# A two-layer vision tower on eight cores: experts on gathered slots, layer 1 mixed straight into turned outputs, layer 0 mixed two heads at a time

## The chip, the cores and the metric

The kernel runs on the 8 cores of one Trainium2 chip. Every core does the same program on four of the 32 images; there is no traffic between cores. The time is that of the slowest core, in microseconds of device time. All matmuls of full fp32 operands show in the trace as two MATMUL instructions for one call; those of fp32r or bf16 operands as one.

## What is computed

Sizes: 32 images of 37 tokens (36 patches of 16x16x3 and a class token), width 256, 16 heads, 8 experts. The computation is four blocks, each followed by a layer norm of the sum with its input:

```python
h = tokens(x)                                   # patches @ W.T + b, class token, position
h = norm(h + attn0(h))                          # 16 heads of 16, causal, softmax
h = norm(h + experts(h))                        # top 2 of 8, at most 14 rows an expert (CAP) per image
h = norm(h + attn1(h))                          # 16 heads of 64, causal, softmax
h = norm(h + ffn1(h))                           # relu(g)**2 * u; activations to 8 bits, weights to -1, 0, 1

# experts
top_vals, top_idx = top_k(x @ Wr.T, 2);  w = softmax(top_vals)
pos = how many earlier (token, choice) pairs of this image chose the same expert;  keep = pos < 14
out[t] = sum over the two choices: w * (x[t] @ We[expert])  where kept, else 0
```

## The kernel before

One core holds four images as two pairs (`g` = 0, 1); an image of a pair (`a` = 0, 1) has its 37 tokens in partitions 0 to 36 or 64 to 100, so that tiles over tokens have 101 rows (GT). The program is written out by hand: each engine has its list of calls, and all waits are semaphores; no scheduler moves anything. `FILLINGS` names, in TensorE's order, which of the 8 PSUM banks each result takes, and `claim` waits until the bank's last holder has been read.

Layer 0's attention computes scores once as they are (`scores0(b, 0)`, for the row maximum) and once turned (`scores0(b, 1)`), subtracts the maximum in PSUM (`row_max` on VectorE, `max_flip`, `keep_nmax`, `less_max`), and takes the exponential on ScalarE into `pt`, keys in partitions. `mix0(g)` multiplies `pt` with the values, one head and one image a call: 37 rows, 64 columns of weights, 17 moving columns, of which the 17th is a one and gives the row sum. `residual0`, `out0_flip` and `out0` project, VectorE takes the norm's statistics, GpSimd adds epsilon and takes the power -1/2 (`deviation`), and `standardise` writes `h1`.

The experts are computed for all 101 rows of a pair and all 8 experts: `experts(g, u)` does two experts in six matmuls of 512 columns, three products of fp32r halves (hi x hi, hi x lo, lo x hi) for two blocks of the depth. ScalarE makes the hi halves of `we`, `v1w` and `o1w`, GpSimd the lo halves (`weight_lo`, 128x1024 at a time). VectorE finds the two experts of a token (`choose_top` to `choose_both`), TensorE counts earlier choices (`places`), and VectorE adds the eight gated outputs one after another (`add_expert`), ahead of norm 1.

Layer 1 projects queries and keys (`project1`, eight calls, kept by ScalarE, which between them also rounds the feed-forward weights in `ternary_round`; VectorE clips them in `ternary_keep`), values in three products (`values1`), and mixes into rows: `mix1(g, j)` gives 65 columns a head, `normalise1` divides by the last of them, `out1_flip` turns the result by TensorE, ScalarE and VectorE split it into hi and lo (`keep_o1t_hi`, `o1t_low`), and `out1` is three products again. After norm 2 comes the quantised feed-forward part, which the change leaves as it is but for bank numbers.

All loads are issued by SyncE in one queue. Two of them wait: `ff_raw[1]` and `ff_raw[2]` lie in the space of the raw expert weights and are loaded when `we_lo_ready` says that these are read.

## Time and profile before

| | |
|---|---|
| median of 3 runs | 128.44 us (127.87 to 130.06) |
| profiled execution | 128.2 us; span of its slowest core (5) 126.3 us |
| spans of the eight cores | 120.6 to 126.3 us |
| busy in the span of core 5 | TensorE 97.9 us, VectorE 64.7, ScalarE 44.2, GpSimd 31.7 |
| mean granted TensorE clock, core 5 | 0.853 |
| moved by DMA | 12.38 MB |

The profile is that of the slowest core. The 1.9 us between its span and the execution's time is start and end. "Issue" as the cause of a wait means that the profile shows nothing that was waited for. PEld is the loading of a matmul's weights, which runs beside matmuls. The granted clock is told in parts of 2.4 GHz; it has two levels, 1.2 and 2.4.

### The profile page before, as it was taken

To read this page: it belongs to the slowest core of one execution; us is meant where nothing else is said; L and a number is where in the kernel's file an instruction comes from. 1 tells how busy PE (TensorE), PEld (TensorE's weight loads), DVE (VectorE), ACT (ScalarE), POOL (GpSimd) and SP (SyncE) were. 2 spreads that over 40 slices of the span, in tenths; PEclk is the share of its full clock that TensorE was granted. 3 is DMA by queue.
4 is the path that set the end of the run, shared out by engine and by line. 5 is a ranking of instruction groups with operands and counts; after the bars stand their busy time and mean duration, and the time that the engine had idled before them with its cause. 6 is when DMAs were issued, how large, how long until landed. Compare 5 with 4: busy or idle time off the path is not lost.

```text
span 126.3 us, 2774 instructions; the slowest of 8 cores (120.6 to 126.3 us)
## 1 busy us (share of the span) xinstructions
PE 97.9 (77%) x1134; PEld 74.9 (59%) x1134; DVE 64.7 (51%) x167; ACT 44.2 (35%) x76; POOL 31.7 (25%) x51
## 2 busy tenths in 40 slices
PE   6863992779998498724999597999999796699730
PEld 6752971239995174503777496887667795344520
DVE  0004340221121579999858770273346436879981
ACT  4000440042015201369339886157411201278200
POOL 6000033000002499644120300003900002730031
PEclk9999998555555558997699959999999999999995
DMA  4989999970000027399500000000000000000002
GB/s 125 204 210 372 285 283 359 340 283 8 0 0 0 0 36 296 130 272 389 213 0 0 0 0 3 5 5 0 5 0 0 5 0 0 0 5 5 0 0 83
DMA packets 3693, 12.38 MB, mean 98 GB/s; under 512 B 352, under 2 KB 1504, under 8 KB 3040
## 3 DMA queue, kind: packets, MB, share of 16 engines
q1 hardware_dynamic: 3680, 12.20, 29.8%
q8 instruction: 9, 0.15, 0.4%
q14 instruction: 4, 0.03, 0.1%
HBM read 11.94 MB, written 0.26 MB: 97 GB/s over the span
## 4 chain that ended last, share of the span: by engine, by line
PE 56%; DVE 18%; issue 9%; DMA 7%; ACT 5%; POOL 2%; SPq 1%; POOLq 1%; DVEq 0%
PE psum L362 51%; DMA cst<-in_consts 7%; DVE gap L996 4%; PE psum L372 3%; DVE chosen L1009 2%; SPq L332 1%; DVE nmax_t L933 1%; DVE hmax L1099 1%; DVE we_lo L983 1%; ACT space_vo L824 1%; PE psum L465 1%; ACT we_hi L750 1%; DVE h L964 1%; ACT space_xw L750 1%; POOL rstd L1300 1%
## 5 line engine op out<-in xcount | busy, mean ns | idle before, releaser
L1306 POOL TENSOR_TENSOR we_lo<-space_we,we_hi 128x1024 fp32r<-128x1024 f32 x4 | 9.3, 2358 | 15.2 <-ACT we_hi L750 15.2
L1298 POOL TENSOR_SCALAR var_eps<-mv 101x1 f32<-101x1 f32 x8 | 1.7, 218 | 44.9 <-DVE mv L959 40.8
L362 PE MATMUL psum<-h2t,space_qk 128*128 128x148 f32 x64 | 10.6, 328 | 0.5 <-ACT h2t L750 0.5
L362 PEld LDWEIGHTS psum<-h2t,space_qk 128*128 128x128 f32 x64 | 9.9, 220 | 1.2 <-issue 0.7
L362 PE MATMUL psum<-space_xw 64*37 64x37 f32 (+1 forms) x280 | 7.3, 208 | 2.7 <-DMA space_xw<-in_xw 1.8
L362 PEld LDWEIGHTS psum<-space_xw 64*37 64x37 f32 (+1 forms) x280 | 5.9, 118 | 4.5 <-DMA space_xw<-in_xw 2.5
L944 DVE RECIPROCAL rsum<-psum 101x4 f32<-101x4 f32 (+1 forms) x10 | 1.9, 194 | 12.8 <-PE psum L362 12.7
L1306 POOL TENSOR_TENSOR o1w_lo<-space_vo,o1w_hi 128x1024 fp32r<-128x1024 f32 x2 | 4.7, 2373 | 14.7 <-ACT o1w_hi L750 14.7
L362 PE MATMUL psum<-we_hi,h1t_hi 128*101 128x512 f32 x16 | 7.9, 491 | 0.0
L362 PEld LDWEIGHTS psum<-v,pt 37*64 37x64 f32 x128 | 7.0, 222 | 1.2 <-issue 1.2
L933 DVE TENSOR_TENSOR nmax_t<-psum,cst 64x592 f32<-64x592 f32 x4 | 3.1, 766 | 8.9 <-PE psum L465 8.9
L362 PE MATMUL psum<-we_lo,h1t_hi 128*101 128x512 f32 x16 | 7.4, 462 | 0.0
L362 PE MATMUL psum<-we_hi,h1t_lo 128*101 128x512 f32 x16 | 7.2, 453 | 0.0
L362 PE MATMUL psum<-v,pt 37*64 37x17 f32 x128 | 7.2, 266 | 0.0
L926 DVE TENSOR_REDUCE nmax<-psum 101x16 f32<-101x592 f32 x4 | 3.0, 772 | 7.5 <-PE psum L362 7.5
L362 PE MATMUL psum<-o1w_hi,we_hi 128*101 128x256 f32 x16 | 4.7, 296 | 2.1 <-DVE we_lo L983 2.1
L768 ACT ACTIVATE pt<-psum 101x592 f32<-101x592 f32 x4 | 2.7, 679 | 9.6 <-PE psum L362 9.5
L750 ACT ACTIVATE space_xw<-psum 128x296 f32<-128x296 f32 x8 | 3.3, 416 | 6.3 <-PE psum L362 6.3
L1168 DVE TENSOR_SCALAR cst<-cst 128x36 f32<-128x36 f32 x2 | 0.5, 238 | 9.9 <-DMA cst<-in_consts 9.9
L1306 POOL TENSOR_TENSOR v1w_lo<-space_vo,v1w_hi 128x1024 fp32r<-128x1024 f32 x2 | 4.7, 2372 | 3.1 <-ACT v1w_hi L750 3.1
L750 ACT ACTIVATE we_hi<-psum 128x404 fp32r<-128x404 f32 x4 | 1.9, 506 | 9.6 <-PE psum L372 9.6
L362 PEld LDWEIGHTS psum<-space_w,pt 37*64 37x64 f32 x128 | 4.1, 134 | 1.8 <-issue 1.6
(173 smaller groups left out, 236.5 us busy)
## 6 DMA issues: line engine op xcount, KB each, us to landing
space_we<-in_we SPq DMA_DIRECT2D x4, 512.0 KB, 11.0
space_qk<-in_qk1w SPq DMA_DIRECT2D x2, 1024.0 KB, 13.9
space_vo<-in_v1w SPq DMA_DIRECT2D x1, 1024.0 KB, 14.9
space_xw<-in_wg SPq DMA_DIRECT2D x1, 1024.0 KB, 16.1
space_we<-in_wu SPq DMA_DIRECT2D x1, 1024.0 KB, 5.0
space_we<-in_wd SPq DMA_DIRECT2D x1, 1024.0 KB, 7.3
space_vo<-in_o1w SPq DMA_DIRECT2D x1, 1024.0 KB, 11.4
space_xw<-in_xw SPq DMA_DIRECT2D x2, 404.0 KB, 4.4
```

The source lines that it names most:

```text
L332: sp.dma_start(xw_t[:, c, :], xw[:, c, :]).then_inc(w_in[f"xw{i}"], 16)
L362: return nc.tensor.matmul(o, l, r, start=first, stop=last)
L372: last = nc.tensor.transpose(ps[0:size, i * step:i * step + GT], src[:, i * size:(i + 1) * size], (ident if id_ is None else id_)[0:GT, 0:GT])
L750: return nc.scalar.activation(o, i, ACT.Copy, scale=scale)
L768: nc.scalar.activation(pt[:, 2 * b:2 * b + 2, :, 0:S], half_banks(f"st{layer}", b), ACT.Exp).then_inc(drained[f"st{layer}"], 1)
L926: nc.vector.tensor_reduce(nmax[b][:, 0:64].rearrange("p (z x) -> p z x", z=2)[:, :, 0:4 * PAIRS], half_banks(f"s{layer}", b), AX.X, ALU.ma ...
L933: nc.vector.tensor_tensor(nmax_t[b][:, :, :, :], x.unsqueeze(2).to_broadcast([64, IMG, 4 * PAIRS, S]), pick_f[0:64].unsqueeze(1).unsqueeze ...
L944: nc.vector.reciprocal(rs, ps[:, :, width]).then_inc(rsum_ready[layer], 1)
L996: nc.vector.tensor_tensor(gap[g][:, :], top[g][:, 1:2], top[g][:, 0:1], ALU.subtract).then_inc(gap_ready, 1)
L1009: nc.vector.tensor_tensor(chosen[g][:, :], first[g][:, :], second[g][:, :], ALU.add).then_inc(chosen_ready, 1)
L1298: nc.gpsimd.tensor_scalar(var_eps[g][:, i:i + 1], mv[g][:, i, 1:2], EPS, None, ALU.add).then_inc(ln_shift[i], 1)
L1306: nc.gpsimd.tensor_tensor(parts[1][:, c], raw[:, c], parts[0][:, c].bitcast(F32), ALU.subtract).then_inc(lo_ready, 1)
```

## The change

Three parts, with what they bring along.

- **Experts.** The count matrix and a table of slot numbers are shifted so that `is_equal` of the count against 14 numbers gives, for each token and expert, a one-hot row of its slot (`slots`). `dispatch` multiplies h1 with it: the result `xs` is the gathered input, turned, 14 columns for each expert and image, padded to 64 per expert. `experts(n)` now multiplies each expert's 64 slots with its raw fp32 weights, the expert z of a couple in PSUM partitions 64z to 64z + 63. `combine` multiplies the results with the one-hot rows times the gates (`spread_gates`, turned by `spread_flip`), on top of the residual that `residual_moe` has put into the same bank. The eight `add_expert` per pair, the hi and lo halves of `we` and `h1t`, and GpSimd's `weight_lo` are gone; `v1w`'s lo half moves to VectorE, beside layer 0's mix. Fillers `keep_warm` stand ahead of the two `residual_moe` (4 each) and after `embed` (6).
- **Layer 1.** The row maximum is joined by the logarithm of the row sum, so that the turned exponentials are already probabilities: `less_rows`, `exp1`, `row_sum`, `log1`, `take_log` come between `row_max` and `max_flip`. `mix1(b)` takes `pt` as the moving operand and the values as weights and so writes outputs with head dimensions in partitions; `normalise1`, `out1_flip` and the hi and lo halves of this output and of `o1w` are gone, and `out1` is one fp32 product.
- **Layer 0.** `v0` is laid out so that both images' halves of all 101 partitions hold values, zero where they don't belong; `mix0` does two heads in one call of 101 rows and 34 moving columns. `values0` computes 64 columns of weights and 128 moving ones a call. `residual0` moves between `max_flip` and `less_max`.
- Epsilon is added on VectorE (`shifted`), not on GpSimd. Every raw weight has a space of its own and no load waits.

```diff
-            for j in range(4):
-                c = slice(1024 * j, 1024 * j + 1024)
-                sp.dma_start(we_raw[:, c], we[:, c]).then_inc(w_in[f"we{j}"], 16)
             sp.dma_start(o0w_t, o0w).then_inc(w_in["o0"], 16)
             sp.dma_start(v1w_raw, v1w).then_inc(w_in["v1"], 16)
...
-            sp.wait_ge(we_lo_ready, 2)
-            sp.dma_start(ff_raw[1], wu).then_inc(w_in["up"], 16)
...
+                for i in range(IMAGES):
+                    for k in range(KD):
+                        for t in range(KD):
+                            last = mm(ps[side(t, SLOT), i * 128:(i + 1) * 128], h0t[:, k, i * SLOT:(i + 1) * SLOT],
+                                      v0w_t[:, k, t * 128:(t + 1) * 128], k == 0, k == KD - 1)
...
-                    for a in range(IMG):
-                        last = mm(ps[side(a, SLOT), h * (D0 + 1):(h + 1) * (D0 + 1)], pt[side(a), j, x, :], v0[side(a), g, h, :])
+                    for a in range(IMG):
+                        i = IMG * g + a
+                        last = mm(ps[side(a, SLOT), n * w:(n + 1) * w], pt[:, j, 2 * i + par, :], v0[0:GT, i, n, :])
...
+            def residual_moe(g, warm):
+                ps = claim(pe, "acc", g)
+                keep_warm(warm, ps)
                 for k in range(KD):
+                    mm(ps[0:GT, k * 128:(k + 1) * 128], h1t[g][:, k, :], ident, k == 0, False)
+            def dispatch():
...
+                    for k in range(KD):
+                        for a in range(IMG):
+                            last = mm(xs_ps(g, a)[:, k], h1[g][side(a), k * 128:(k + 1) * 128], slot_of[g][side(a), :, :])
+            def experts(n):
...
+                for u in (2 * n, 2 * n + 1):
+                    pe.wait_ge(w_in[f"we{u}"], 16)
+                    for k in range(KD):
+                        for z in range(2):
+                            last = mm(ps[64 * z:64 * z + 64, u % 2 * D:(u % 2 + 1) * D], xs[:, k, 2 * u + z, :],
+                                      we_t[:, u, k, z * D:(z + 1) * D], k == 0, k == KD - 1)
+            def combine(g):
+                pe.wait_ge(drained["gt"], g + 1)
+                pe.wait_ge(drained["ye"], 2)
+                for u in range(E // 2):
+                    last = mm(bank_of("acc", g)[0:GT, 0:D], spread_t[g][:, u, :], ys[:, u, :], False, u == E // 2 - 1)
...
+                        for z in range(2):
+                            for a in range(IMG):
+                                c = (4 * g + i) * S
+                                last = mm(psum[64 * z:64 * z + 64, BANKS_OF["ot1", b][a], c:c + S],
+                                          v1[g][side(a), D1 * (8 * b + i + 4 * z):D1 * (8 * b + i + 4 * z + 1)], pt[side(a), 2 * b + z, 4 * g + i, 0:S])
...
-                    last = mm_parts(ps[0:GT, 0:D], o1t_hi[g][:, k, :], o1t_lo[g][:, k, :], o1w_hi[:, k, :], o1w_lo[:, k, :],
-                                    False, k == KO - 1)
+                    last = mm(ps[0:GT, 0:D], o1t[:, g, k, 0:GT], o1w_t[:, k, :], False, k == KO - 1)
...
+            def exp1(b):
+                act.wait_ge(drained["s1"], b + 1)
+                nc.scalar.activation(p1[b][:, :, :, :], p1[b][:, :, :, :], ACT.Exp).then_inc(p1_exp, 1)
+            def log1(b):
+                act.wait_ge(psum1_ready, b + 1)
+                nc.scalar.activation(lse1[b][:, :, :], psum1[b][:, :, :], ACT.Ln).then_inc(lse1_ready, 1)
...
+            def less_rows(b):
+                dve.wait_ge(nmax_ready, b + 1)
+                nc.vector.tensor_tensor(p1[b][:, :, :, :], half_banks("s1", b), nmax_of(b).unsqueeze(3).to_broadcast([GT, 2, 4 * PAIRS, S]),
+                                        ALU.add).then_inc(drained["s1"], 1)
+            def row_sum(b):
+                dve.wait_ge(p1_exp, b + 1)
+                nc.vector.tensor_reduce(psum1[b][:, :, :], p1[b][:, :, :, :], AX.X, ALU.add).then_inc(psum1_ready, 1)
+            def take_log(b):
+                dve.wait_ge(lse1_ready, b + 1)
+                nc.vector.tensor_tensor(nmax_of(b), nmax_of(b), lse1[b][:, :, :], ALU.subtract).then_inc(less_lse, 1)
...
+                nc.vector.tensor_tensor(slot_of[g][:, :, :], bank_of("place", g)[0:GT, 0:E].unsqueeze(2).to_broadcast([GT, E, CAP]),
+                                        place_of.unsqueeze(1).to_broadcast([GT, E, CAP]), ALU.is_equal).then_inc(drained["place"], 1)
```

Of the order, three places matter. On TensorE, from the routing on, before (`we_hi` and `we_lo` are the halves of the expert weights, `h_1` is the second pair's h1, `chosen` the chosen experts):

```order
L372 MATMUL psum<-cst,h_1 128x101 x2
L362 MATMUL psum<-cst,h1t 101x8 x2
L362 MATMUL psum<-we_hi,h1t_hi 101x512
L362 MATMUL psum<-we_lo,h1t_hi 101x512
L362 MATMUL psum<-we_hi,h1t_lo 101x512
L362 MATMUL psum<-we_hi,h1t_hi 101x512
L362 MATMUL psum<-we_lo,h1t_hi 101x512
L362 MATMUL psum<-we_hi,h1t_lo 101x512
L362 MATMUL psum<-chosen,before_b 101x8
L362 MATMUL psum<-we_hi,h1t_hi 101x512
```

and now, the same place:

```order
L370 MATMUL psum<-ones_b 128x512 x4
L370 MATMUL psum<-cst,h1t 101x128 x2
L370 MATMUL psum<-ones_b 128x512 x4
L370 MATMUL psum<-cst,h1t 101x128 x2
L370 MATMUL psum<-chosen,before_b 101x8 x2
L370 MATMUL psum<-slot_of,h_0 128x112 x4
L370 MATMUL psum<-slot_of,h_1 128x112 x4
L370 MATMUL psum<-we_raw,xs 64x256 x8
L380 MATMUL psum<-cst,spread 128x101 x8
L370 MATMUL psum<-we_raw,xs 64x256 x8
L370 MATMUL psum<-wabs,ones 128x1 x2
L370 MATMUL psum<-ys,spread_t 101x256 x8
```

The expert matmuls no longer run ahead of the routing's result: they stand behind the counts, the gathering and its copies. On ScalarE in layer 1, before (`space_xw` are queries and keys, `space_w` the values, `we_hi` at the end the hi half of the turned outputs):

```order
L750 ACTIVATE space_xw<-psum 128x296 x4
L768 ACTIVATE pt<-psum 101x16x37
L750 ACTIVATE space_xw<-psum 128x296
L750 ACTIVATE o1w_hi<-space_vo 128x1024 x2
L750 ACTIVATE space_w<-psum 101x512
L768 ACTIVATE pt<-psum 101x16x37
L750 ACTIVATE space_w<-psum 101x512
L750 ACTIVATE we_hi<-psum 128x404 x4
```

and now:

```order
L838 ACT_TABLE_LOAD
L838 ACTIVATE lse_0<-psum_0 101x16
L780 ACTIVATE space_xw<-psum 128x296 x3
L801 ACT_TABLE_LOAD
L801 ACTIVATE pt<-psum 101x16x37
L834 ACTIVATE p_1<-p_1 101x592
L780 ACTIVATE space_w<-psum 101x512 x2
L838 ACT_TABLE_LOAD
L838 ACTIVATE lse_1<-psum_1 101x16
L780 ACTIVATE o1t<-psum 128x2x4x37
L801 ACT_TABLE_LOAD
L801 ACTIVATE pt<-psum 101x16x37
```

Four table loads have come in, each ahead of the activation that switches between logarithm and exponential. On TensorE at the end of layer 1, now (`space_w` the values, `space_vo` the output weights; the 48 matmuls `o1w_hi,we_hi` and their like, and the turns of `o_0` and `o_1` between them, are gone):

```order
L370 MATMUL psum<-pt,space_w 64x37 x32
L370 MATMUL psum<-h_0,cst 101x256
L475 MATMUL psum<-cst,nmax 128x101
L370 MATMUL psum<-space_vo,o1t 101x256 x4
L370 MATMUL psum<-nmax_t,ones 37x296 x4
L370 MATMUL psum<-h_1,cst 101x256
L370 MATMUL psum<-space_vo,o1t 101x256 x4
L370 MATMUL psum<-pt,space_w 64x37 x32
L370 MATMUL psum<-space_vo,o1t 101x256 x8
```

The second half's maximum is flipped only behind the first half's mix.

## Rows read from the trace of the kernel before

**Rows 1.** Spans and mean granted clock of two of the cores.
```profile
core 0: 120.8 us, clock 0.878
core 5: 126.3 us, clock 0.853
```

**Rows 2.** The page: the chain that ended last, by engine.
```profile
PE 56%; DVE 18%; issue 9%; DMA 7%; ACT 5%; POOL 2%; SPq 1%; POOLq 1%; DVEq 0%
```

**Rows 3.** Timeline of core 5: start, us, engine, line, operation, [idle before]; layer 0's attention.
```profile
14.46 1.89 PE L362 MATMUL psum<-space_w,h0t 128*101 128x256 f32 x8
...
21.50 1.24 PE L362 MATMUL psum<-q_of,k 32*37 32x74 f32 x39 [2.38 <-issue]
...
27.55 3.60 PE L362 MATMUL psum<-v,pt 37*64 37x17 f32 x64
...
31.07 1.18 PE L362 MATMUL psum<-cst,h0t 128*101 128x128 f32 x4
...
32.18 3.60 PE L362 MATMUL psum<-v,pt 37*64 37x17 f32 x64
...
44.19 0.82 PE L362 MATMUL psum<-cst,h1t 128*101 128x8 f32 x4 [0.52 <-ACT h1t L750]
```

**Rows 4.** Busy time of the engines by stretch, core 5; PEclk is the sixth number.
```profile
27.00:38.00 11.00, 11.00 (x149) 9.85 (x142) 1.36 (x4) 1.95 (x3) 0.00 (x0) 0.50 0.08 29
...
57.00:62.00 5.00, 3.54 (x9) 2.55 (x10) 4.93 (x14) 4.06 (x8) 1.29 (x1) 0.66 0.94 368
```

**Rows 5.** Timeline of core 5: routing and experts.
```profile
43.49 7.00 POOL L1306 TENSOR_TENSOR we_lo<-space_we,we_hi 128x1024 fp32r<-128x1024 f32 x3
...
45.56 4.95 DVE L996 TENSOR_TENSOR gap<-top 101x1 f32<-101x1 f32 x1
...
56.05 2.26 DVE L1009 TENSOR_TENSOR chosen<-first,second 101x8 bf16<-101x8 f32 x1
...
58.46 0.18 PE L362 MATMUL psum<-chosen,before_b 101*101 101x8 bf16 x1 [4.00 <-DVE chosen L1009]
...
65.60 2.38 ACT L820 ACTIVATE space_xw<-space_xw,magic_t,winv 128x1024 f32<-128x1024 f32 x2
...
71.73 5.95 PE L362 MATMUL psum<-h2t,space_qk 128*128 128x148 f32 x32 [0.52 <-ACT h2t L750]
```

**Rows 6.** Timeline of core 5: rows that price a matmul or a weight load at the full clock.
```profile
78.61 0.68 PEld L362 LDWEIGHTS psum<-space_xw 64*37 64x37 f32 x64 [0.96 <-ACT space_xw L750]
...
99.44 0.78 PEld L372 LDWEIGHTS psum<-cst,o 101*128 101x128 f32 x8
...
113.78 1.89 PE L362 MATMUL psum<-ones_b 128*128 128x512 bf16 x8
```

**Rows 7.** Timeline of core 5: layer 1, and the first table load.
```profile
0.73 1.28 ACT L839 ACT_TABLE_LOAD   x1 [0.73 <-PEq L1438]
...
83.57 1.21 DVE L1156 TENSOR_SCALAR wq<-space_we 128x2048 bf16<-128x2048 f32 x1
...
84.58 0.68 ACT L768 ACTIVATE pt<-psum 101x592 f32<-101x592 f32 x1 [0.25 <-PE psum L362]
84.81 0.69 DVE L1158 TENSOR_SCALAR wq<-wq 128x2048 bf16<-128x2048 bf16 x1
...
87.07 0.77 DVE L926 TENSOR_REDUCE nmax<-psum 101x16 f32<-101x592 f32 x1 [1.57 <-PE psum L362]
...
90.34 1.15 PE L362 MATMUL psum<-space_w,pt 37*64 37x65 f32 x32
...
103.00 0.43 DVE L956 BATCH_NORM_STATS2 stats<-psum 101x6 f32<-101x256 f32 x1 [1.29 <-PE psum L362]
...
105.79 0.48 DVE L1065 TENSOR_SCALAR acc<-psum,mv 101x256 f32<-101x256 f32 x1
...
108.97 1.90 PE L362 MATMUL psum<-wq,xqt 128*101 128x512 bf16 x8 [0.51 <-issue]
```

**Rows 8.** A piece of the chain that ended last: 24 of `out1`'s matmuls.
```profile
101.28 3.09 PE psum L362 x24
```

576 lines of the change are left out of this document (277 added, 299 removed), and 15 rows, old and new, of the table FILLINGS.

## The prediction

> **What bounds the kernel now.** I looked at the cores first: one of them, core 5, takes 126.3 us where core 0 takes 120.8, on a slightly lower mean clock [rows 1]. It sets the time, so all times below are its own; the execution took 128.2 us for a span of 126.3, and lies 0.2 below the median of 128.44, so that a sum made against it needs no correction. Then the chain that ended last: TensorE holds 56% and VectorE 18% [rows 2], so it is a chain through both and not one full engine. Read in order of time, the timeline gives four stretches, and I take each for itself.
>
> Up to 35.8 us comes layer 0's attention. TensorE stands still for 2.38 us ahead of 21.50 with no cause shown; this is what core 0 lacks, and most of why core 5 is last [rows 3]. From 27 to 38 us TensorE is busy all the time at a granted clock of 0.50, that is at 1.2 GHz [rows 4]: two mixes of 3.60 us and a residual of 1.1 us [rows 3]. From 44.19, where the routing starts, to 71.73, where layer 1's projections start, is the expert stage, 27.5 us [rows 3, 5]. Here VectorE is the one to watch: a subtraction of one column takes 4.95 us, from 45.56 to 50.51, and GpSimd's lo halves run from 43.49 to 50.49; the sum `chosen` takes 2.26 us and TensorE waits 4.00 us for it [rows 5]. VectorE's small operations don't compute that long, they are held while GpSimd works on large tiles in SBUF. The Trainium skill, page "SBUF — State Buffer", on the shared port pair, says that the two engines lock it for a whole instruction; by that rule, the trace agrees, and the sum is the same with or without it. From 71.73 to 108.97, where the feed-forward part starts, is layer 1's attention, 37.2 us, and the last 17.3 us are the feed-forward part, which hardly changes [rows 5, 7].
>
> **Layer 0.** `mix0` goes from 32 to 16 calls a pair, that is from 64 to 32 instructions of 3.60/64 = 0.056 us at the half clock. What sets the 0.056? At the full clock eight loads of 128 fp32 columns of weights take 0.78 us [rows 6], 0.098 each; 64 columns at the half clock are again 0.098, and two tiles in different rows side by side give 0.049. So the mix is bound by loading weights, two at a time. Now the tiles have all 101 rows and differ only in their columns of the array. No row of this trace has such a pair. If they still load two at a time, a pair costs 32 x 0.056 = 1.8 us and 3.6 us go; if they take turns, nothing goes. The nearest row is layer 1's scores: 64 loads of 37 columns in 0.68 us [rows 6], 0.0106 each, where two at a time by rows alone would give 0.098 x 37/128/2 = 0.014 and four at a time 0.007. It lies between, on the side where columns overlap too, and I take the gain of 3.6. The residual of 1.1 us moves into the wait of `less_max` for VectorE's copy of 0.8 us, at both halves, and costs nothing more than 0.1 there. `values0` moves the same 2048 columns in twice the calls, 1.89 us now [rows 3] if column halves overlap, 3.5 if not, of which the copies of q and k hide 0.2. `shifted` puts 0.2 us on VectorE for each norm and takes 0.3 from GpSimd. With the order flip, flip, out, out I get the first h1 0.8 us earlier after the mix, and both routings behind the second flip: 0.1 lost. The lo half of `v1w` is now VectorE's, two passes near 1.2 us beside the mix, where VectorE did 0.7; it ends about 30.6, ahead of the mix's end. Sum of layer 0: 3.6 + 1.1 + 0.7 = **5.4 us gained**.
>
> **The expert stage**, with the routing's start at 0. Two routings 0.9. VectorE's choice takes 1.3 us a pair without the stalls, so it is ready at 3.0. TensorE fills with two times four fillers of 0.21 us at the full, 0.43 at the half clock (eight take 1.89 at the full one [rows 6]) and 0.5 or 0.9 of residual; it starts at half, and I let it rise in the middle: 4.8. Here the fillers cost 1.8 us. Counts, one-hot and gathering: 1.8, to 6.6. Two copies on each of two engines 0.8, to 7.4. `experts`: 32 instructions of 256 moving fp32 columns, 1.89/8 = 0.22 us each [rows 3], 7.0 us in turn and 3.5 if the halves overlap; with them eight turns of 0.1. I take 3.5 + 0.8, to 11.7. The last copy 0.7, `combine` 16 x 0.22 = 3.5, to 15.9. Between the pairs nothing waits but the norm: statistics, power, standardise 2.4 for the first pair, but it starts after the first 1.8 of `combine`, so the turned h2 of pair 0 is kept at 17.1. From here ScalarE decides: keeping it 0.7, three roundings of 1.2 (two take 2.38 [rows 5]), the first values 0.6, and the keeping of pair 1 0.4, to 22.3. Queries start at 22.3 where they started at 27.5. **5.2 us gained**, of which I strike 0.9 for some dozen hand-overs counted at nothing: 4.3. The stage loses 8 x 0.43 us of `add_expert` and the held VectorE, and gets a chain that runs through all engines in turn instead. The clock hides in it: all TensorE terms are at 2.4 GHz from 4.8 on. Before, after a wait of 4.00 us, TensorE had a granted clock of 0.66 in 57 to 62 us [rows 4, 5]; the waits now are under 1 us each.
>
> **Layer 1**, with the queries' start at 0. The scores of the first half come at 5.4, since ScalarE keeps four blocks with three roundings between them (6.9 before in this core, at the half clock in part). Then a new chain: maximum 0.77 [rows 7], `less_rows` as long, exponential 0.68 [rows 7], sum 0.77, logarithm. Ahead of the logarithm stands a table load of 1.28 us [rows 7]; four of them came in. For the first half it is all hidden: ready at 10.8, and the second half's scores keep TensorE until 12.7. In the second half it is bare. VectorE first clips the third weight, 1.21 + 0.69 [rows 7], to 15.8; maximum, `less_rows` to 17.5, exponential 18.1, and ScalarE, held until then, keeps two blocks of values (1.2) beside the sum, loads the table (1.28), takes the logarithm: 20.7. Copies of the first mix's output to 21.4. TensorE, ready at 19.4, waits 2 us. `out1` half of pair 0 1.75, `less_max`, residual, half of pair 1 1.8, to 26.0; second mix 1.1, copies 0.6, 27.7; the two last halves 1.8 each: pair 0's sum is full at 29.5, pair 1's at 31.3. Prices: `mix1` is 64 instructions a half instead of 4 x 32 in all at 1.15 us a group [rows 7], four tiles at a time instead of two, 2.0 us for both instead of 4.6. `out1` is 32 instructions of 0.22, 7.0 us, instead of 48 at 3.09/24 = 0.13 [rows 8], 6.2: it gets dearer by 0.8. Before, pair 0's sum was full at 102.95, 31.3 after the queries' start, and the centring waited until 105.79 behind VectorE's lo halves [rows 7]. That wait of 2.2 us goes; the feed-forward part starts 4.4 us after pair 0's sum, at 34.0 instead of 37.2. **3.2 us gained.**
>
> One sentence apart on the loads: the Trainium skill, page "ScalarE: Activation LUTs", section on table sets, budgets 2.7 us for a switch; with it the bare load in the second half would cost 1.4 more and the sum would end 1.4 later, but the row says 1.28. The same section names one set with both functions, by which no load at all would be needed in between; the instruction list has four, so this is not how the program is built.
>
> **Loads by DMA.** Nothing waits in SyncE's queue any more, and 12 MB run through in one go, at the 330 GB/s of the start until about 40 us; first uses lie behind that for all but the early ones, whose order is kept. Against it: the 2.38 us of TensorE came while the queue was full [rows 3], and the queue is now full for longer. I leave the one stall in, and bound a second one by 0 and 2.4.
>
> Sum: 128.2 - 5.4 - 4.3 - 3.2 = 115.3, plus 0.7 for one third of a second stall: **116 us**.
>
> **The rivals.** *Weights of column halves load in turn (17%).* `mix0` stays at 3.6 us a pair: 116 + 3.6 = 119.6. For it: no row shows two tiles of the same rows overlapping alone. Against it: the 0.0106 us above [rows 6]. The Trainium skill, page "TensorE: Matmul & The Clock Gate", section on packing small matmuls, says that a weight load overlaps with running matmuls only where the row groups differ; its rule makes this case. *The clock stays at 1.2 GHz through the expert stage (13%).* Gathering, experts, turns and combining double, 0.9 + 3.5 + 0.8 + 3.5 less what VectorE's copies hide, and the fillers 0.9: between 3 and 9, taken as 6: 122. For it: layer 0's mix was busy without a gap and stayed at 0.50 [rows 4]. Against it: the fillers are dense. *The column halves of the array take turns in everything (5%), the case that ends slower.* `values0` +1.5, `mix0` +3.6; and experts go from 0.11 to 0.22 us an instruction at the full and 0.44 at the half clock, 32 x 0.33 = 10.6: 131.7. It turns slower than before from 0.33 us an expert instruction on, (128.2 - 116 - 5.1)/32 = 0.22 above 0.11. Against it: the scores again, whose four tiles take 0.011 us each. *TensorE's instructions stall a second time (8%)*: 118.4 to 120. *Better than forecast (7%)*: no stall on any core, the clock high from the mix on: 112. *The forecast (50%)*: 113.5 to 118.5.
>
> **How the numbers follow.** The likeliest is the sum, 116. From 111.5 to 123.5 lie the forecast, the first rival, most of the second and both small ones. A measurement of this kernel tells about 2%, 2.6 us, from no change. Faster than 125.9: all but the third rival and the tail of the second and of mixtures, 0.88; within 2% 0.07; slower 0.05.
>
> **What would show each step.** Right, if: `mix0` is two groups of 32 instructions of about 1.8 us; no VectorE operation of one or eight columns is longer than 0.3 us; from the first routing to the first query matmul are 23 us; VectorE's `row_max` of the second half stands behind the clip, and TensorE waits about 2 us ahead of the second `max_flip`; four table loads of 1.3 us; 34 us of layer 1. Wrong, if: the granted clock from gathering to combining is 0.5; `experts` takes 0.2 us an instruction; TensorE shows more waits of "issue" ahead of 40 us; or a chain I take as hidden, ScalarE's queue in layer 1 above all, comes out on top.

## The result

| | kernel before | changed kernel |
|---|---|---|
| median of the runs | 128.38 us (127.87 to 130.06, 6 runs) | 117.65 us (117.00 to 118.03, 6 runs) |
| profiled execution: time, span of the slowest core | 128.2, 126.3 us (core 5) | 117.28, 115.2 us (core 4) |
| ratio | | 0.9152, 95% interval 0.9108 to 0.9196 |

The kernel became 8.5% faster: 117.65 us where 116 were forecast. Ratios with an interval leave out executions in which one die ran at a lower clock than the other; where too few others were left for one, the ratio of the medians over all executions stands, without an interval.

Spans and clocks of the changed kernel, as in [rows 1]:

```profile
core 4: 115.2 us, clock 0.888
core 5: 110.3 us, clock 0.931
```

and two lines of its page: the chain that ended last by engine, against [rows 2], and TensorE's granted clock in 40 slices of 2.9 us.

```profile
PEclk9999999975595579999589999999859996799996
...
PE 53%; DVE 17%; ACT 11%; DMA 6%; issue 6%; POOL 1%; SPq 1%; POOLq 1%; DVEq 0%
```

ScalarE's share of the chain has doubled, GpSimd's has halved, and the clock falls in five places ahead of the end. To see what that costs I cut every core's timeline at five marks: first query matmul of layer 0, first mix, first routing matmul, first query matmul of layer 1, first gate_up matmul. The stages in us, as the mean over the cores (in brackets lowest and highest):

| kernel | to mix | mix to routing | expert stage | layer 1 | feed-forward |
|---|---|---|---|---|---|
| before | 13.3 (11.5-15.2) | 15.9 (15.4-16.6) | 27.0 (26.7-27.5) | 36.1 (35.6-37.2) | 17.4 (17.4-17.5) |
| changed | 11.5 (11.4-11.9) | 10.9 (9.4-11.5) | 26.3 (23.8-27.7) | 34.9 (33.9-36.0) | 17.6 (17.2-18.7) |

Of the slowest cores, core 5 before and core 4 after, the first mark lies 0.9 us sooner, and the stages differ by -3.7, -5.2, -1.0, -1.5 and +1.3 us: 11.1 together, which is the whole difference of the spans.

The stage times here and below come from one profiled execution of each kernel. The expert stage was 26.3 us on average in the changed kernel, and 26.4 and 27.4 us in two of the experiments whose edits touch only layer 1. So a difference of 1 us between two such averages shows little by itself.

**Layer 0.** Timeline of core 4 of the changed kernel (columns as in [rows 3], whose lines these answer):

```profile
13.66 1.97 PE L370 MATMUL psum<-space_w,h0t 128*64 128x128 f32 x32
...
19.47 0.60 PE L370 MATMUL psum<-cst,h0t 128*101 128x128 f32 x4
20.49 0.70 PE L370 MATMUL psum<-nmax_t,ones 32*37 32x296 f32 x8 [0.42 <-DVE nmax_t L1005]
...
22.93 0.66 PE L370 MATMUL psum<-v,pt 101*64 101x34 f32 x16
...
25.03 1.93 PE L370 MATMUL psum<-v,pt 101*64 101x34 f32 x32 [0.57 <-issue]
```

`values0` with four times the instructions takes 1.97 us where it took 1.89; a pair of `mix0` takes 1.93 where it took 3.60, both at a granted clock of 0.50; the residual fits into the wait for the turned maximum. No stall like the 2.38 us of [rows 3] is left on any core; cores 4 and 6 have a shorter one, of 0.57 and 0.58 us, ahead of the second pair's mix.

**The expert stage.** The same core, TensorE and VectorE; the rows against [rows 5]:

```profile
35.46 0.17 DVE L1075 CAST top_atf<-top_at 101x2 f32<-101x2 uint32 x1
35.71 1.87 PE L370 MATMUL psum<-ones_b 128*128 128x512 bf16 x4
...
37.53 0.17 DVE L1084 TENSOR_TENSOR chosen<-first,second 101x8 bf16<-101x8 f32 x1
38.23 1.91 PE L370 MATMUL psum<-ones_b 128*128 128x512 bf16 x4
39.93 1.06 PE L370 MATMUL psum<-cst,h1t 128*101 128x128 f32 x4
40.79 0.30 PE L370 MATMUL psum<-chosen,before_b 101*101 101x8 bf16 x2
...
43.46 1.95 PE L370 MATMUL psum<-we_raw,xs 128*64 128x256 f32 x16 [0.83 <-issue]
...
49.02 3.67 PE L370 MATMUL psum<-ys,spread_t 128*101 128x256 f32 x16 [0.35 <-DVE ys L1056]
...
55.29 0.72 PE L370 MATMUL psum<-v1w_hi,h2t_hi 128*101 128x512 f32 x1 [1.47 <-POOL h2t_lo L1348]
```

VectorE's choice is ready at 37.70, and nothing of it is held any more. TensorE gets to it at 40.79: its eight fillers, 1.89 us for all eight in [rows 6], take 1.87 and 1.91 us for four each. From 43.46 on it runs at full speed, 16 expert instructions in 1.95 us. Then it waits 1.47 us for the tokens: for ScalarE's two copies of them, and last for GpSimd's low part. Two windows, busy time of each engine and the granted clock (the sixth number):

```profile
36.00:40.00 4.00, 4.00 (x13) 2.21 (x12) 1.25 (x10) 0.22 (x2) 0.00 (x0) 0.50 0.87 357
...
56.00:60.00 4.00, 4.00 (x16) 2.86 (x15) 0.30 (x1) 2.41 (x3) 0.00 (x0) 0.67 0.00 0
```

The clock is at its lower level, 1.2 GHz, through the fillers, and again for most of the values that follow the wait.

**Layer 1**, the same core, all engines, against [rows 7]:

```profile
74.56 1.21 DVE L1222 TENSOR_SCALAR wq<-ff_raw 128x2048 bf16<-128x2048 f32 x1
...
78.62 1.19 ACT L780 ACTIVATE space_w<-psum 101x512 f32<-101x512 f32 x2
...
79.83 1.28 ACT L838 ACT_TABLE_LOAD   x1
81.61 0.31 PE L475 MATMUL psum<-cst,nmax 101*128 101x101 f32 x1 [0.75 <-DVE nmax L999]
82.07 3.29 PE L370 MATMUL psum<-space_vo,o1t 128*101 128x256 f32 x8 [0.16 <-DVE o1t L1060]
...
86.72 1.89 PE L370 MATMUL psum<-space_vo,o1t 128*101 128x256 f32 x8
88.55 1.14 PE L370 MATMUL psum<-pt,space_w 37*64 37x37 f32 x64
```

The second half's logarithm has its table load bare, as forecast. Behind TensorE's wait the first eight `out1` instructions take 3.29 us, the next eight 1.89. In cores 0, 1, 4 and 7 layer 1 takes 35.6 to 36.0 us, in the other four 33.9 to 34.3. The wait alone doesn't decide it: core 2 waits longer and keeps its clock.

```profile
81.56 0.30 PE L475 MATMUL psum<-cst,nmax 101*128 101x101 f32 x1 [0.91 <-DVE nmax L999]
82.03 1.94 PE L370 MATMUL psum<-space_vo,o1t 128*101 128x256 f32 x8 [0.16 <-DVE o1t L1060]
```

### The profile page after: what moved, and what is told of

Same layout as the page of the kernel before. It is cut to its first block, busy times and chain, and to the rows that moved or that the text cites. A ratio compares the mean times of both kernels' runs of the same rounds, so it can differ in the third digit from the quotient of the medians.

```text
span 115.2 us, 2671 instructions; the slowest of 8 cores (110.3 to 115.2 us)
## 1 busy us (share of the span) xinstructions
PE 92.6 (80%) x1108; PEld 67.3 (58%) x1108; DVE 52.1 (45%) x151; ACT 45.7 (40%) x79; POOL 13.9 (12%) x41
## 4 chain that ended last, share of the span: by engine, by line
PE 53%; DVE 17%; ACT 11%; DMA 6%; issue 6%; POOL 1%; SPq 1%; POOLq 1%; DVEq 0%
PE psum L370 49%; DMA cst<-in_consts 6%; PE psum L380 3%; ACT ff_raw L876 3%; DVE nmax_t L1005 2%; SPq L345 1%; ACT space_xw L780 1%; DVE stats L1018 1%; ACT space_w L780 1%; ACT L838 1%; DVE hmax L1164 1%; DVE space_vo L1160 1%; DVE wq L1222 1%; POOL rstd L1342 1%; DVE h L1033 1%
## 5 line engine op out<-in xcount | busy, mean ns | idle before, releaser
L1342 POOL TENSOR_TENSOR rstd<-var_eps,mhalf 101x1 f32<-101x1 f32 x8 | 4.5, 561 | 81.8 <-DVE var_eps L1028 55.7
L370 PE MATMUL psum<-ones_b 128*128 128x512 bf16 x30 | 9.5, 445 | 0.0
L370 PE MATMUL psum<-space_vo,o1t 128*101 128x256 f32 x32 | 8.9, 433 | 0.8 <-DVE o1t L1060 0.8
L370 PEld LDWEIGHTS psum<-space_vo,o1t 128*101 128x101 f32 x32 | 5.8, 186 | 2.8 <-DVE o1t L1060 0.7
L876 ACT ACTIVATE ff_raw<-ff_raw,magic_t,winv 128x1024 f32<-128x1024 f32 x6 | 7.3, 1244 | 0.0
L870 ACT ACTIVATE wq<-ff_raw 128x1024 bf16<-128x1024 f32 x6 | 6.3, 1058 | 0.0
L370 PE MATMUL psum<-wq,xqt 128*101 128x512 bf16 x16 | 5.3, 489 | 0.8 <-issue 0.8
L370 PE MATMUL psum<-v1w_hi,h2t_hi 128*101 128x512 f32 x8 | 4.0, 503 | 1.5 <-POOL h2t_lo L1348 1.5
L370 PE MATMUL psum<-we_raw,xs 128*64 128x256 f32 x32 | 3.9, 384 | 0.8 <-issue 0.8
L370 PE MATMUL psum<-ones_b,few_ones 128*32 128x64 bf16 x72 | 3.6, 230 | 1.1 <-DVE ones_b L1227 1.1
## 6 DMA issues: line engine op xcount, KB each, us to landing
space_qk<-in_qk1w SPq DMA_DIRECT2D x2, 1024.0 KB, 22.1
ff_raw<-in_wg SPq DMA_DIRECT2D x1, 1024.0 KB, 17.1
ff_raw<-in_wu SPq DMA_DIRECT2D x1, 1024.0 KB, 22.1
```

The source lines that it names most:

```text
L370: return nc.tensor.matmul(o, l, r, start=first, stop=last)
L870: nc.scalar.activation(wq[:, i, c], ff_raw[i][:, c], ACT.Abs, accum_out=wabs[:, 2 * i + half:2 * i + half + 1]).then_inc(wabs_ready, 1)
L876: nc.scalar.activation(x, x, ACT.Identity, scale=winv[:, i:i + 1], bias=magic_t[:, :]).then_inc(wround, 1)
L1342: nc.gpsimd.tensor_tensor(rstd[g][:, i:i + 1], var_eps[g][:, i:i + 1], mhalf[0:GT, :], ALU.pow).then_inc(ln_rstd[i], 1)
```

## The experiments

Each edit is made to the changed kernel. Times are medians over all executions; the kernel before, on the same chip, took 128.06 us beside the first four, 128.12 beside the next four, 129.59 beside the next three and 128.22 beside the last.

**First four: one suspected cost each.** The fillers ahead of the counts taken out:

```diff
-            residual_moe(0, 4)
-            residual_moe(1, 4)
+            residual_moe(0, 0)
+            residual_moe(1, 0)
```

> The changed kernel without the eight fillers ahead of the two residuals of the experts (the last step of each pair's routing). Theory A (the fillers delay the counts): on the slowest core the choice of experts was ready at 37.7 us and the counts began at 40.8, so up to 3.1 us of the expert stage go, ratio to the kernel before 0.89 against 0.915. Theory B (the fillers hold the clock up for what follows): the granted clock stays at 1.2 GHz until the values of layer 1; gathering, experts, turns and combination double, 1.0 + 1.8 + 0.5 + 1.8 + 1.8 us on the chain, 6.9 less 3.1 are 3.8 us lost, ratio 0.945.

Measured: 117.56 us, ratio 0.9163 (0.9057 to 0.927); expert stage 26.3 us (26.0 to 26.6), layer 1 34.4. Core 6:

```profile
41.45 2.05 PE L370 MATMUL psum<-slot_of,h 37*128 37x112 f32 x16
44.33 3.68 PE L370 MATMUL psum<-we_raw,xs 128*64 128x256 f32 x16 [0.83 <-issue]
```

Without fillers TensorE comes to the counts in time, but gathers in 2.05 us where it took 1.17, and 16 expert instructions take 3.68 where they took 1.95. What is saved on fillers is lost on a clock still at 1.2 GHz (granted clock 0.50 from 41.4 to 48 us). Both ways come to 26.3: each theory named a real cost, and neither gave the time.

Column halves of the array not alternated, in `mix0` (all eight calls of one image, then the other's) and `experts`:

```diff
-                for n in range(HP):
...
-                    for a in range(IMG):
+                for a in range(IMG):
+                    for n in range(HP):
...
-                    for k in range(KD):
-                        for z in range(2):
+                    for z in range(2):
+                        for k in range(KD):
```

> The same work and results, but neighbouring matmuls of the mix of layer 0 and of the experts use the same 64 columns of the array: the loop over the column half is the outer one. Theory A (loads and matmuls of different column halves overlap, which is why an expert instruction of 256 columns took 0.12 us): experts' groups of 16 go from 1.95 to about 3.7 us, mix groups of 32 double, in all 3.5 + 2 to 3.5 us, ratio near 0.96. Theory B (no overlap by columns, the instructions are that short anyway): no change, 0.915.

Measured: 118.99 us, ratio of the medians 0.929. From mix to routing 12.3 us where it was 10.9. At a granted clock of 1.00, core 7 here, and then core 2 of the changed kernel:

```profile
24.72 2.83 PE L370 MATMUL psum<-v,pt 101*64 101x34 f32 x56 [0.21 <-ACT pt L801]
```

```profile
24.13 1.59 PE L370 MATMUL psum<-v,pt 101*64 101x34 f32 x48 [0.21 <-ACT pt L801]
```

That is 0.051 us an instruction in turn and 0.033 alternating: in the mix the halves overlap, and the order of the calls decides it, though by a factor of 1.5 and not of 2. The 0.051 is what a load of 64 columns comes to by [rows 6], half of 0.098. `experts` doesn't care: 1.97 and 2.00 us for 16 instructions, as before the edit, where theory A had 3.7. There each half still got only two calls in a row. Whether that is why, or whether an instruction with 64 columns of weights is that short in any order (theory B), no run shows.

The logarithm replaced by a copy, so that no table is loaded around it; layer 1's attention weights are then wrong:

```diff
-                nc.scalar.activation(lse1[b][:, :, :], psum1[b][:, :, :], ACT.Ln).then_inc(lse1_ready, 1)
+                nc.scalar.activation(lse1[b][:, :, :], psum1[b][:, :, :], ACT.Copy).then_inc(lse1_ready, 1)
```

> Leaves out the logarithm: the row sum is copied in its place, so the probabilities of layer 1 are wrong, and ScalarE needs one table for the whole kernel. Theory A (one of the four table loads lies bare, ahead of the second logarithm): 1.3 us less, ratio 0.905. Theory B (they are all hidden): 0.915. Theory C (two or more lie bare, or the wait behind them costs the clock of layer 1's output as well): 2.5 to 3 us less, 0.895.

Measured: 116.24 us, ratio of the medians 0.908. Layer 1 takes 32.6 us in all eight cores: 1.3 less than the 33.9 of three cores that kept their clock, so one table load is what is bare (theory A), and with the wait gone no core loses its clock in `out1`. But six cores now lose it in the feed-forward part, 18.6 to 19.1 us instead of 17.2: part of the gain is given back there.

Three 128 x 1024 subtractions on GpSimd, with a result that nobody reads, put back into the routing:

```diff
             deviation(1, 0)
+            for j in range(3):
...
+                nc.gpsimd.tensor_tensor(unused[:, :], we_raw[:, 1024 * j:1024 * j + 1024], we_raw[:, 3072:4096], ALU.subtract).then_inc(unused_done, 1)
```

> The changed kernel with three of GpSimd's 128x1024 subtractions put back where they stood before, behind the first norm; nothing reads their result. Theory A (GpSimd's large operations hold VectorE's small ones): one operation of one column takes 4 to 5 us again, the choice of experts is ready near 43.5 instead of 37.7 us, the counts begin 3 us later, ratio 0.935 to 0.94. Theory B (the long operation had another cause, such as a fetch of instructions): no change, 0.915.

Measured: 119.83 us, ratio 0.9414 (0.9312 to 0.9516); the expert stage takes 29.5 us (29.0 to 30.4). GpSimd and VectorE in core 2:

```profile
32.85 7.33 POOL L1396 TENSOR_TENSOR unused<-we_raw 128x1024 f32<-128x1024 f32 x3
...
35.37 2.34 DVE L1077 CAST top_atf<-top_at 101x2 f32<-101x2 uint32 x1
37.75 0.23 DVE L1081 TENSOR_SCALAR first<-cst,top_atf 101x8 f32<-101x8 f32 x1
37.89 2.32 DVE L1082 TENSOR_SCALAR second<-cst,top_atf 101x8 f32<-101x8 f32 x1
```

Two elements a row take 2.34 us, until the subtraction that runs beside them ends; `first`, which comes just between two, takes 0.23. So the stalls of [rows 5] were GpSimd's doing. Moving its work away was worth 3.2 us of the expert stage by this, and 2.2 of the kernel's median. The Trainium skill, page "SBUF — State Buffer", section "SBUF: two separate sides", calls the shared port pair an exclusive lock, which one of the two engines has "for the whole instruction"; that agrees with these rows, where the held operations end with the subtraction.

**Next four: the clock, and the order.** Four fillers in the wait of 1.66 us ahead of the flips of the first h1:

```diff
+            keep_warm(4, banks[6])
             h1_flip(0)
```

> Edit: TensorE gets four more 128x512 bf16 filler matmuls in the wait ahead of the flips of the first normalised tokens (1.66 us of waiting at 31.6 in the changed kernel). Nothing else changes. Theory A (the expert stage missed its forecast because the eight fillers ahead of the counts ran at half the clock, 0.43 to 0.47 us each): the clock is up again by the time of those eight, they take 0.23 us each, the counts start when the choice of pair 1 is ready and not 2.5 us later, and the expert stage (first routing matmul to first query matmul, 26.3 us on average over the cores) is 1.5 to 2.5 us shorter; the kernel 115.2 to 116.2 us. Theory B (TensorE's order of waits, not its clock, sets the stage): the stage stays within 0.5 us of 26.3 and the kernel within 117 to 118 us; if the four fillers outlast the wait at the half clock, the routing starts 0.2 us later.

Measured: 117.24 us, ratio of the medians 0.915, no different; but the expert stage is 24.4 us on average, between 22.1 and 27.0. In cores 3 and 4, the two of 22.1 us, the clock stays up from the fillers on. Core 3:

```profile
31.36 1.91 PE L370 MATMUL psum<-ones_b 128*128 128x512 bf16 x4
...
35.31 1.02 PE L370 MATMUL psum<-ones_b 128*128 128x512 bf16 x4
...
37.91 0.22 PE L370 MATMUL psum<-chosen,before_b 101*101 101x8 bf16 x2
...
52.35 0.45 PE L370 MATMUL psum<-v1w_hi,h2t_hi 128*101 128x512 f32 x1 [1.47 <-POOL h2t_lo L1349]
...
56.43 4.27 PE L370 MATMUL psum<-h2t,space_qk 128*128 128x148 f32 x32 [0.52 <-ACT h2t L781]
```

Theory A is right for those cores. In core 2 (27.0 us) part of the fillers, half of the experts and most of the values still ran at 1.2 GHz, and cores 3 and 4 lost 1.6 us again in layer 1 (35.6 us against 33.9 to 34.1 in cores 2, 6 and 7). The cores that ended last, 0 and 1, had an expert stage of 23.7 us, but took 37.8 and 38.0 in layer 1 and 18.5 in the feed-forward part, at a mean granted clock of 0.854, lower than in any core of the changed kernel. The slowest core sets the time, so the kernel gained nothing.

Fillers ahead of pair 0's values:

```diff
+            keep_warm(4, banks[7])
             h2_flip(0)
+            keep_warm(6, banks[5])
             values1(0, 0)
```

> Edit: four filler matmuls ahead of the flips of the first expert output (after the sums) and six ahead of layer 1's value products of pair 0, where TensorE waits 0.44 and 1.47 us in the changed kernel and then runs the first eight products at half the clock (0.43 us apart against 0.23). Theory A (the clock fell for want of work in these two waits): the twelve products take 2.8 us and not 4.4, so that the second flip and the queries start about 1.5 us sooner, unless ScalarE is then late with its copies (it was forecast as the bound there); expert stage 25 to 26 us, kernel 116 to 117 us. Theory B (the clock falls here for a reason other than idle TensorE): the products stay at 4.4 us, and the fillers add what they outlast the waits by, up to 1 us: 117.5 to 118.5 us.

Measured: 117.53 us, ratio of the medians 0.917; expert stage 25.8 (25.2 to 26.5), layer 1 34.1 in all cores (33.9 to 34.4). The twelve products now take 2.8 us in cores 0, 4 and 7, as theory A had them, with a wait of 0.2 for 1.47. But the stage is shorter by only 0.5 us on average, which is no more than such averages differ by anyway, and the same holds for the 0.8 of layer 1; the median shows nothing. The slowest core, 7, had started 1.3 to 1.7 us later than the others, since it waited for a load:

```profile
13.56 0.65 PE L370 MATMUL psum<-h0t,space_w 128*128 128x148 f32 x3 [1.53 <-DMA space_w<-in_qk0w]
```

and it lost its clock in the feed-forward part.

Only the order in layer 1:

```diff
             keep_nmax(1, 0)
-            ternary_keep(2)
...
             keep_nmax(1, 1)
+            ternary_keep(2)
...
             max_flip(1, 1)
+            less_max(1, 1)
             out1(0, 0, 4)
-            less_max(1, 1)
```

> Edit: only the order in layer 1. VectorE's two passes over the third ternary weight (1.21 and 0.69 us) move from ahead of the second half's maximum to behind its turned maximum; TensorE adds the second half's turned maximum ahead of the first half's output products and not behind four of them. Theory A (the chain maximum, exponential, sum, logarithm, turned maximum of the second half sets the stage): layer 1 (first query matmul to first gate_up matmul) is 1.5 to 2.5 us shorter than 34.9 us on average, and where the clock fell to 1.2 GHz in the output products (2 of 5 cores or so) the fall costs less, because those products no longer stand ahead of the mix: kernel 115 to 116.3 us. Theory B (ScalarE's queue of copies, exponentials and two table loads sets it): the logarithm starts no sooner, the stage is 0 to 0.7 us shorter, kernel 117 to 117.7 us.

Measured: 121.49 us, ratio of the medians 0.948, above the changed kernel's 117.65 by 3%; layer 1 takes 37.2 us (36.0 to 38.1), the feed-forward part 18.8. Core 5, ScalarE and TensorE:

```profile
80.96 0.60 ACT L780 ACTIVATE space_w<-psum 101x512 f32<-101x512 f32 x1 [0.80 <-PE psum L370]
81.58 1.28 ACT L838 ACT_TABLE_LOAD   x1
...
84.52 1.22 PE L370 MATMUL psum<-nmax_t,ones 32*37 32x296 f32 x8 [0.86 <-DVE nmax_t L1005]
85.66 3.74 PE L370 MATMUL psum<-space_vo,o1t 128*101 128x256 f32 x8
```

Both theories fall short. The sum was ready at 80.08, but ScalarE loaded the table only at 81.58, behind a copy that had waited for the last value matmul: B's reason. And `less_max` moved forward put a second wait of 0.86 us onto TensorE, after which eight `out1` instructions take 3.74; all eight cores lose their clock there, and no core's layer 1 is under 36.0 us. The order that looks shorter cost 2.3 us. The two moves weren't run apart.

All three together, with the low parts last in the values and six fillers in layer 1:

```diff
                 for k in range(KD):
-                    last = mm_parts(ps[0:GT, :], h2t_hi[g][:, k, :], h2t_lo[g][:, k, :], v1w_hi[:, k, c], v1w_lo[:, k, c],
...
+                    mm(ps[0:GT, :], h2t_hi[g][:, k, :], v1w_hi[:, k, c], k == 0, False)
+                    mm(ps[0:GT, :], h2t_hi[g][:, k, :], v1w_lo[:, k, c], False, False)
+                if u == 0:
+                    pe.wait_ge(h2t_ready, g + 1)
+                for k in range(KD):
+                    last = mm(ps[0:GT, :], h2t_lo[g][:, k, :], v1w_hi[:, k, c], False, k == KD - 1)
```

> Edit: the three before together, and two more: layer 1's value products issue the eight that need only the high parts of the tokens first, and wait for GpSimd's low parts only ahead of the four others; four and two fillers stand ahead of layer 1's second turned maximum. If the gains are independent and as theory A has them (2.0, 1.5 and 2.0 us, and 0.6 for the values' order), the kernel takes 112 to 113 us; if each shortens a wait that the next thing (ScalarE) sets, the sum is smaller than the parts: 114 to 116 us.

Measured: 114.92 us, ratio 0.8998 (0.892 to 0.9076). Expert stage 24.1 us (23.6 to 25.4): no core above 25.4. Layer 1 34.7: with fillers in its waits the order of the run before costs no clock, and gains nothing either. Feed-forward 18.2; five cores lose the clock there.

**The next three: where the order counts, and fillers alone.** The logarithm ahead of the value copies, with the fillers ahead of layer 1, the values' order and VectorE's third clip behind the second turned maximum, as in the run before; `less_max` stands where the changed kernel has it:

```diff
+            log1(1)
             keep_v1(1, 0)
             keep_v1(1, 1)
-            log1(1)
...
             less_max(1, 1)
             residual1(1)
-            out1(1, 0, 4)
+            out1(1, 0, 2)
             mix1(1)
+            out1(1, 2, 4)
```

> Edit against the changed kernel: the fillers of the two runs before (four ahead of the flips of the first normalised tokens, four and six ahead of layer 1's value products of pair 0), the values' order with the low parts last, and in layer 1: ScalarE takes the logarithm of the second half ahead of its two copies of pair 1's values and not behind them; VectorE's third ternary weight goes behind the second turned maximum; TensorE adds the turned maximum behind four of the output products as in the changed kernel, and mixes the second half after two and not four of pair 1's. Theory A (the logarithm, which ScalarE reached only after values that TensorE had just finished, is what the second half's chain waited for; the last order left it there and so gained nothing): layer 1 is 32.5 to 33.5 us where it was 34.3 to 34.9 in the run with everything together, and the kernel 112.5 to 113.5 us. Theory B (TensorE's own work from the first mix on, 10.5 of 12.7 us, sets it): layer 1 34 to 34.5 us, kernel 114 to 114.5 us.

Measured: 113.16 us, ratio of the medians 0.873; layer 1 32.3 us (32.0 to 32.6) in every core. ScalarE and TensorE, core 0:

```profile
72.39 0.68 ACT L842 ACTIVATE p<-p 101x592 f32<-101x592 f32 x1
73.09 1.28 ACT L846 ACT_TABLE_LOAD   x1
...
76.25 0.25 PE L475 MATMUL psum<-cst,nmax 101*128 101x101 f32 x1
76.49 1.94 PE L370 MATMUL psum<-space_vo,o1t 128*101 128x256 f32 x8
```

The load follows on the exponential, the flip of the maximum waits for nothing, and `out1` runs at 0.24 us an instruction. Theory A holds, and no filler stands in this stretch: with the wait gone the clock stays. Three moves were made in layer 1 at once (the logarithm, the clip and TensorE's `out1` around the second mix), so the gain is theirs together.

No order touched, fillers in six waits:

```diff
+            keep_warm(4, banks[4])
             out0_flip(0)
...
+            keep_warm(4, banks[3])
             max_flip(1, 1)
...
+            keep_warm(6, banks[5])
             pe.wait_ge(drained["y1"], 1)
             xr_flip(0)
```

> Edit: no order of the changed kernel is touched; TensorE only gets fillers in six waits: four ahead of the flips of layer 0's outputs, four ahead of the flips of the first normalised tokens, four and six ahead of pair 0's values, four ahead of layer 1's second turned maximum, six ahead of the flip of the rounded tokens. Theory A (what the forecast lacked is the clock alone): in most cores the expert stage is the 22.1 us that two cores showed with four fillers, or less since pair 0's values then take 2.8 us and not 4.4; layer 0's output products take 0.23 us each and not 0.46 (1.7 us off the stretch from mix to routing); layer 1 34.0 and the feed-forward 17.2 in nearly all cores; the kernel 110 to 112.5 us. Theory B (some cores lose the clock whatever the fillers do, and the slowest of eight sets the time): the mean core gains 3 us or more, the slowest under 2: 115 to 117 us.

Measured: 114.80 us (113.33 to 117.06), ratio of the medians 0.886; mix to routing 10.0, expert stage 24.0 (22.4 to 25.7), layer 1 34.5, feed-forward 17.2 in all eight cores. Core 3 has its clock throughout:

```profile
23.00:36.00 13.00, 10.52 (x115) 6.89 (x116) 7.89 (x29) 5.34 (x12) 1.11 (x2) 1.00 1.00 286
36.00:58.00 22.00, 19.72 (x139) 14.70 (x137) 10.41 (x39) 13.56 (x25) 2.60 (x4) 1.00 0.27 100
58.00:92.00 34.00, 30.55 (x526) 21.69 (x525) 15.71 (x37) 15.38 (x25) 2.92 (x10) 1.00 0.01 2
```

The truth lies between the theories: the fillers are worth 2.9 us of the median, half or less of what A said. Cores still differ in when their clock rises, and in layer 1 all of them take 34.1 to 34.8 us where cores that kept their clock without fillers took 33.9.

The order and the fillers together, that is, the first of these three with two sets of fillers in addition:

```diff
+            keep_warm(4, banks[4])
             out0_flip(0)
...
+            keep_warm(6, banks[5])
             pe.wait_ge(drained["y1"], 1)
```

> Edit: the first of these three runs, with the fillers ahead of layer 0's flips and ahead of the flip of the rounded tokens in addition. If theory A holds in both other runs the gains add: the kernel takes 108.5 to 111 us. If only the clock counts, it is the second's time within 0.5 us; if only the order counts, the first's.

Measured: 112.29 us (111.03 to 114.62), ratio of the medians 0.867, the best of all: 5.4 us below the changed kernel's own median, and below the first of these three by less than the runs can tell. The gains don't add: 108.5 to 111 us was expected if they did. Mix to routing 10.1 us, expert stage 24.1, layer 1 32.5, feed-forward 17.2.

**The last**, on the best: ScalarE's third rounding behind the copies of pair 1's tokens, and two fillers for six ahead of the values.

```diff
             ternary_round(0, 1)
-            ternary_round(1, 0)
             keep_v1(0, 0)
             keep_h2t(1)
+            ternary_round(1, 0)
             ternary_round(1, 1)
```

> Edit against the best run so far: ScalarE rounds the first half of the second ternary weight behind its copies of pair 1's turned tokens and not ahead of pair 0's values; two fillers and not six stand ahead of those values. In the core of that run whose clock never fell, the expert stage took 22.0 us, ScalarE ran three roundings in a row for 3.50 us and copied the values 1.5 us after they were ready. Theory A (ScalarE is the bound at the end of the expert stage once the clock is held, as forecast): the stage is 0.7 to 1.2 us shorter, 21 us in the cores with the clock up, and layer 1 longer by at most 0.5; the kernel 110.3 to 111.8 us. Theory B (TensorE's values are the bound, and the roundings only move into layer 1's first copies): the stage 0 to 0.3 us shorter, layer 1 longer by as much, the kernel 111 to 112.5 us; with two fillers in place of six some cores may also lose the clock there.

Measured: 113.24 us (110.51 to 114.67), ratio of the medians 0.883. The expert stage is 22.7 us on average, 1.4 shorter, 21.7 in the four best cores against 22.0 in the best core before; layer 1 is 34.4, 1.9 longer, more than either theory had. In core 4 TensorE waits 1.84 us for layer 1's first keys where it waited 0.71. Nearer to theory B: the rounding moved from one stage into the next, and cost more there than it had here. The time is no better.

## Why the prediction came out as it did

The time came out 1.7 us above the forecast and within its range, and in part that is luck. Against 128.2 - 5.4 - 4.3 - 3.2 = 115.3 the profiled execution took 117.28. In the slowest cores the expert stage gained 3.3 us less than forecast, layer 1 1.7 less, the mix 0.2 less, and the feed-forward part lost 1.3: 6.5 us too little. Against that stand 4.6 us that were not in the sum, 3.7 of them in the stretch up to the mix and 0.9 ahead of it. Without these the time would have been near 122 us.

**Layer 0 (5.4 forecast).** Right in size: mix to routing fell by 5.2 us in the slowest cores, and a pair of the mix at the half clock takes 1.93 us where 1.8 was forecast. That column halves overlap was worked out from layer 1's scores, and the alternation experiment shows it for the mix: 0.051 against 0.033 us. For `values0` the forecast had twice the calls and the same 2048 columns; in truth it is 32 instructions of 128 columns for 8 of 256, 4096 columns, and the 1.89 us forecast came out as 1.97 all the same. The rule cited for the first rival, the Trainium skill's "TensorE: Matmul & The Clock Gate", section on packing small matmuls, has a load overlap only where the row groups differ; here they are the same and only the columns differ, and the measurement decides. *Not forecast*: the stretch up to the mix, 1.8 us shorter on average and 3.7 in the slowest core. 2.38 of it is the stall, which I had left in and even added 0.7 to; the same instructions stall on no core of any run, and why it is gone is open. Nor was it most of why core 5 was last, as the forecast has it: of the 5.5 us between cores 5 and 0 it is 2.4. The rest of the stretch, 1.3, is mostly clock: `less_max` takes 0.70 us where it took 1.22, with a residual and a wait of 0.42 in place of a wait of 0.86. What kept the clock there, the moved residual, the six fillers behind `embed` or the stall's absence, no run separates.

**The expert stage (4.3 forecast) is the term that was mis-sized: 1.0 us in the slowest cores, 0.7 on average.** Its marks, from the routing's start:

| | forecast | changed kernel, core 4 | core 3 with early fillers, clock up |
|---|---|---|---|
| counts start | 4.8 | 6.4 | 3.6 |
| experts start | 7.4 | 9.1 | 6.2 |
| combining ends | 15.9 | 18.3 | 15.4 |
| pair 0's values start | 17.8 (17.1 and a copy of 0.7) | 20.9 | 18.1 |
| queries start | 22.3, with allowance 23.2 | 26.6 | 22.1 |

The failed step is "I let it rise in the middle": the clock stayed at 1.2 GHz through all eight fillers in core 4, 1.6 us more. And "all TensorE terms are at 2.4 GHz from 4.8 on" failed once more behind the wait at the end, where most of the values ran at 0.43 us apart instead of 0.23. The second mistake is in the hand-over there: GpSimd's low half of the tokens takes 0.57 us and stood nowhere in the sum; it is the last 0.9 of TensorE's wait of 1.47, and ScalarE's copies, which the sum had, are the rest. And ScalarE wasn't the bound there: ahead of pair 1's tokens it waits 0.59 us for TensorE even in the core that kept its clock. Where the clock was held the stage took 22.1 us, so the chain of copies and matmuls was priced well and the clock was not; but fillers priced too dear for that core, 1.2 us, cancel there against what was left out. The removal of the held VectorE was real and worth 3.2 us of the stage by the GpSimd experiment.

The second rival, the half clock, came true in part: not 6 us all through, but 1.6 at the fillers and about 1.6 at the values (12 products from 55.29 to 59.65, 4.4 us, against 2.8 at 0.23 us each). The fillers that I counted against it did not prevent it.

**Layer 1 (3.2 forecast).** 34.0 us came out as 33.9 in cores 2, 3 and 6; in core 4 it was 35.7, since the clock fell after the very wait that was forecast, and the `out1` behind it lost 1.4 us. I named that wait and did not ask what it does to the clock. Its length was wrong: about 2 us forecast, 0.75 in core 4 and 0.91 in core 2. TensorE came to it 0.3 us later than forecast, and from the flip to the second mix 5.3 us passed in core 2 instead of 4.6, so that the 33.9 is a sum of misses that cancel. The one bare table load is shown by the run without the logarithm, 1.3 us. ScalarE's queue, which could "come out on top", held the logarithm together with the clip: moving the clip gained nothing while two copies stood ahead of the logarithm, and moving both gained 1.7 us below the cores that had kept their clock. Moving the logarithm alone wasn't run. **The feed-forward part** was taken as unchanged: it was, but for 1.3 us of clock in two of eight cores.

**The loads** held up only the start: in three cores of the changed kernel TensorE waits 0.8 to 1.1 us for layer 0's query weights, and behind 18 us none of its engines waits for a load. The forecast's 0.7 for a second stall was for nothing.

What stays open: why cores with the same instructions lose their clock or not behind the same wait, and get it back at different points. The expert stage spreads from 22.0 to 25.4 us in the best kernel, and the slowest core pays for it.

## What to carry to other kernels

When a change thins out TensorE's work, price its matmuls at both clocks, and at each wait ahead of dense work ask first what the clock does there. Look for what stands in an in-order queue ahead of the step on the chain (here two copies ahead of a logarithm) before moving the step that looks expensive; an order that only turns one wait into two can cost more than it saves. Filler matmuls inside waits are worth it only if they begin early enough for the work that follows, and a kernel on eight cores gains only what its slowest core gains.

## What the runs showed of the hardware

- TensorE's weight loads of 64 columns from the same 101 rows overlap if the calls alternate between the column halves: 0.033 us an instruction at the full clock (0.060 at 1.2 GHz), 0.051 if eight calls in a row go to one half.
- The clock can fall behind waits that I would have called small: eight `out1` instructions took 3.29 us behind a wait of 0.75 us (granted clock 0.57 from 82 to 86 us), and 1.94 in the same place with no wait. It isn't certain. In the changed kernel and the five experiments that leave layer 1's order and its logarithm as they were, without fillers there, the wait ahead of `out1` is 0.49 to 0.91 us, and 14 of 48 cores lose their clock behind it. In the six that removed or filled it, none of 48 does; with the second wait of 0.86 us behind it, all eight do.
- VectorE operations on two or eight elements a row, both tensors in SBUF, take 2.3 us beside a GpSimd subtraction of 128 x 1024 fp32, even with a single tensor as input.
- A switch between exponential and logarithm took a table load of 1.28 us each time, both ways.
